# Sum of gathered expert outputs in two parts, and the second attention's projection and gate chain by halves of the rows

## What was changed

The sum of a pair is split. ScalarE puts the residual into PSUM with a copy (after a matmul of zeros has opened the bank), TensorE adds picks 0 to 2 when they are there, does other work, and adds pick 3 last; gathers of pick 3 count on other semaphores. The transposes of a pair come after the first part of the next pair's sum. The gate input of the first half is computed before the last pair's last pick, values and gate of the first half before the last transposes, the rest for the second half after them. ScalarE and VectorE follow in that order by halves; the scaling of the keys moves from ScalarE to VectorE.

```diff
--- before.py
+++ after.py
...
+        def gathered(t, k):
+            if k < TOP0 - 1:
+                return back_ld[t], 16 * (k + 1)
+            return scattered[t % TOP0], 16 * (NT + t // TOP0 + 1)
         def pair_bank(t):
...
+        Z_MM, KG_MM, K_MM, Q_MM = (1, 4), (2, 5), (3, 6), (7, 8)
         TURNED_IN = (0, 1, 0, 1)
...
                 if len(asked) >= 2:
-                    before, pick = asked[-2]
-                    pool.wait_ge(back_ld[before], 16 * (pick + 1))
+                    pool.wait_ge(*gathered(*asked[-2]))
                 asked.append((t, k))
...
                     out=BACK[t][:, k, :], out_offset=None, in_=yg,
-                    in_offset=bass.IndirectOffsetOnAxis(ap=packed[:, n:n + 1], axis=0)).then_inc(back_ld[t], 16)
+                    in_offset=bass.IndirectOffsetOnAxis(ap=packed[:, n:n + 1], axis=0)).then_inc(gathered(t, k)[0], 16)
...
+                for p in range(NT // 2):
+                    if p % 2 == 0:
+                        act.wait_ge(tiles_done, N + p // 2 + 1)
+                    act.activation(bank(4 + p), flat(XB[:, 2 * p:2 * p + 2, :]), ACT.Copy).then_inc(y_seeded, 1)
+            halves = [slice(hf * BANK, (hf + 1) * BANK) for hf in range(2)]
+            def z_copy(hf):
+                act.wait_ge(g_mm, Z_MM[hf])
+                act.activation(KGL[0:16, halves[hf]], bank(4 + hf)[0:16, :], ACT.Copy).then_inc(z_ready, 1)
+            def gate_abs(hf):
+                act.wait_ge(g_mm, KG_MM[hf])
+                act.activation(KGL[:, halves[hf]], bank(6 + hf), ACT.Abs, bias=bkg[:, 0:1]).then_inc(kg_abs, 1)
+            def gate_exp(hf):
+                act.wait_ge(kg_abs, hf + 1)
+                return ch.mark(act.activation(KGL[:, halves[hf]], KGL[:, halves[hf]], ACT.Exp, scale=-1.0))
+            def gate_ln(hf, exponent):
+                ch.need(exponent)
+                act.activation(KGL[:, halves[hf]], KGL[:, halves[hf]], ACT.Ln, bias=1.0).then_inc(kg_ln, 1)
+            def value_hi(k, b0, hf):
+                act.wait_ge(vt_mm, 2 * k + hf + 1)
+                act.activation(VTH[:, k, halves[hf]], bank(b0 + hf), ACT.Copy).then_inc(vt_hi, 1)
             def layernorm_pairs(dst, hi):
...
                                            scale=rstd[:, t:t + 1]).then_inc(x_act, 1)
+                    if p == 3:
+                        gate_abs(0)
                     act.wait_ge(tp_done, NT // 2 + p + 1)
...
                                    bank(p).rearrange("p (t k c) -> p t k c", t=2, k=KD), ACT.Copy).then_inc(hi_done, 1)
+                    if p == 2:
+                        z_copy(0)
...
-            for hf in range(2):
-                act.wait_ge(g_mm, hf + 1)
-                act.activation(KGL[0:16, hf * BANK:(hf + 1) * BANK], bank(4 + hf)[0:16, :], ACT.Copy).then_inc(z_ready, 1)
-            def value_hi(k, b0):
-                for hf in range(2):
-                    act.wait_ge(vt_mm, 2 * k + hf + 1)
-                    act.activation(VTH[:, k, hf * BANK:(hf + 1) * BANK], bank(b0 + hf), ACT.Copy).then_inc(vt_hi, 1)
-            value_hi(0, 0)
-            halves = [slice(hf * BANK, (hf + 1) * BANK) for hf in range(2)]
-            for hf in range(2):
-                act.wait_ge(g_mm, 3 + hf)
-                act.activation(KGL[:, halves[hf]], bank(6 + hf), ACT.Abs, bias=bkg[:, 0:1]).then_inc(kg_abs, 1)
-            for hf in range(2):
-                act.wait_ge(kg_abs, hf + 1)
-                exps = ch.mark(act.activation(KGL[:, halves[hf]], KGL[:, halves[hf]], ACT.Exp, scale=-1.0))
-            ch.need(exps)
-            for hf in range(2):
-                act.activation(KGL[:, halves[hf]], KGL[:, halves[hf]], ACT.Ln, bias=1.0).then_inc(kg_ln, 1)
-            for hf in range(2):
-                act.wait_ge(g_mm, 5 + hf)
-                act.activation(KT[:, hf * BANK:(hf + 1) * BANK], bank(2 + hf), ACT.Copy, scale=KSCALE).then_inc(k_ready, 1)
+            exponent = gate_exp(0)
+            value_hi(0, 0, 0)
+            z_copy(1)
+            gate_ln(0, exponent)
+            value_hi(0, 0, 1)
+            gate_abs(1)
+            exponent = gate_exp(1)
+            gate_ln(1, exponent)
             for hf in range(2):
...
             for hf in range(2):
-                act.wait_ge(g_mm, 7 + hf)
+                act.wait_ge(g_mm, Q_MM[hf])
                 act.activation(QT[:, hf * BANK:(hf + 1) * BANK], bank(4 + hf), ACT.Copy).then_inc(q_ready, 1)
-            value_hi(1, 6)
+            for hf in range(2):
+                value_hi(1, 6, hf)
             for p in range(NT // 2):
...
                     scale(p)
-                    if p > 0:
-                        low(p - 1)
-                low(NT // 2 - 1)
+                    if p < 2:
+                        low(p)
+                for p in (2, 3):
+                    low(p)
...
             halves = [slice(hf * BANK, (hf + 1) * BANK) for hf in range(2)]
-            for hf in range(2):
+            def gate_read(hf):
                 dve.wait_ge(kg_abs, hf + 1)
...
-            def value_lo(k, b0):
-                for hf in range(2):
-                    dve.wait_ge(vt_hi, 2 * k + hf + 1)
-                    c = slice(hf * BANK, (hf + 1) * BANK)
-                    dve.tensor_tensor(VTL[:, k, c], bank(b0 + hf), VTH[:, k, c].bitcast(F32), ALU.subtract
-                                      ).then_inc(vt_lo, 1)
-            value_lo(0, 0)
-            dve.wait_ge(g_read, 2)
-            for hf in range(2):
+            def key_read(hf):
+                dve.wait_ge(g_mm, K_MM[hf])
+                dve.tensor_scalar(KT[:, halves[hf]], bank(2 + hf), KSCALE, None, ALU.mult).then_inc(k_ready, 1)
+            def value_lo(k, b0, hf):
+                dve.wait_ge(vt_hi, 2 * k + hf + 1)
+                dve.tensor_tensor(VTL[:, k, halves[hf]], bank(b0 + hf), VTH[:, k, halves[hf]].bitcast(F32), ALU.subtract
+                                  ).then_inc(vt_lo, 1)
+            def log_sigmoid(hf):
+                dve.wait_ge(g_read, hf + 1)
                 dve.wait_ge(kg_ln, hf + 1)
...
                                          op1=ALU.subtract).then_inc(kg_log_sigmoid, 1)
+            gate_read(0)
+            key_read(0)
+            value_lo(0, 0, 0)
+            log_sigmoid(0)
+            value_lo(0, 0, 1)
+            gate_read(1)
+            key_read(1)
+            log_sigmoid(1)
             def kv_product(v):
...
                 if v == LATE_VALUES_AT:
-                    value_lo(1, 6)
+                    for hf in range(2):
+                        value_lo(1, 6, hf)
                 dve.wait_ge(d1_done, v + 1)
...
-            def sum_pair(p):
-                pe.wait_ge(diag_ready, 2 * TOP0 * (p + 1))
+            def sum_picks(p, picks):
                 for t in (2 * p, 2 * p + 1):
-                    pe.matmul(pair_bank(t), ident[:], XB[:, t, :], start=(t % 2 == 0), stop=False, skip_group_check=True)
-                    pe.wait_ge(back_ld[t], 16 * TOP0)
-                    for k in range(TOP0):
+                    pe.wait_ge(*gathered(t, picks[-1]))
+                    for k in picks:
                         ins = pe.matmul(pair_bank(t), DIAG[t, k], BACK[t][:, k, :], start=False, stop=(k == TOP0 - 1),
                                         skip_group_check=True)
-                ins.then_inc(pair_sum, 1)
+                return ins
+            def sum_first(p):
+                pe.wait_ge(diag_ready, 2 * TOP0 * (p + 1))
+                pe.wait_ge(y_seeded, p + 1)
+                sum_picks(p, range(TOP0 - 1))
+            def sum_last(p):
+                sum_picks(p, range(TOP0 - 1, TOP0)).then_inc(pair_sum, 1)
+            def turn_pair(p):
+                for t in (2 * p, 2 * p + 1):
+                    wait_x(pe, 1, t)
+                for t in range(2):
+                    for k in range(KD):
+                        ins = pe.transpose(bank(p)[:, (2 * t + k) * P:(2 * t + k + 1) * P],
+                                           XA[:, 2 * p + t, k * P:(k + 1) * P], ident[:])
+                ins.then_inc(tp_done, 1)
...
                     if t >= HALF:
-                        pe.wait_ge(y_seeded, t // 2 - 1)
+                        pe.wait_ge(y_seeded, NT // 2 + t // 2 - 1)
                     lhs = [(HTH[:, k, t * P:(t + 1) * P], HTL[:, k, t * P:(t + 1) * P]) for k in range(KD)]
...
                     if i < 2 * CHUNKS and c == 0:
-                        pe.wait_ge(y_seeded, 2 + (hf + 1) * NT // 4)
+                        pe.wait_ge(y_seeded, NT // 2 + 2 + (hf + 1) * NT // 4)
                     _, _, _, _, dh, dl = quad_slot(q)
...
+                for p in range(NT // 2):
+                    if p == 2:
+                        pe.wait_ge(y_evac, N)
+                    ins = pe.matmul(bank(4 + p), zb[:, 0:P], zb[:], start=True, stop=True, skip_group_check=True)
+                    if p % 2:
+                        ins.then_inc(tiles_done, 1)
             pe.wait_ge(ld_x, 16)
...
             sparse_pe()
```

(51 more changed lines are left out.)

## What the kernel has to compute

```python
# end of the first mixture: the weighted sum of each token's 4 picked outputs
sel = jnp.take_along_axis(out, top_idx[..., None], axis=2)
y = jnp.sum(sel * top_w[..., None], axis=2)
# residual and _layernorm over the 256 columns, then the second attention:
q = x @ Wq.T
k = x @ Wk.T * SCALE
kg = x @ Wkg1.T @ Wkg2.T + bkg2
v = x @ Wv.T
gproj = x @ Wg.T + bg
gk = jax.nn.log_sigmoid(heads(kg, dk)) / NORM
def step(S, inp):
    qt, kt, vt, gt = inp
    S = S * jnp.exp(gt)[..., None] + kt[..., None] * vt[..., None, :]
    ot = jnp.einsum('bhk,bhkv->bhv', qt, S)
    return (S, ot)
```

## The kernel as it stood

| what | before |
|---|---|
| median of 3 runs | 607.1 us |
| lowest, highest | 603.06, 619.09 us |
| the profiled execution's time | 604.37 us |
| its span | 602.6 us |
| granted TensorE clock, mean | 0.946 |
| TensorE matmul busy | 528.3 us (88%) |
| VectorE busy | 323.8 us (54%) |
| ScalarE busy | 229.3 us (38%) |
| GpSimd busy | 348.9 us (58%) |

### Profiler output for the unedited kernel

One profiled execution on the slowest core, in us unless ns is written; L12 is line 12 of the kernel. 1 busy time (PEld: TensorE's weight loads), 2 busy tenths in 40 slices (PEclk: granted clock), 3 DMA queues, 4 the chain that ended last, 5 costly groups with the idle time before them and its releaser, 6 DMA issues.

```text
span 602.6 us, 9569 instructions
## 1 busy us (share of the span) xinstructions
PE 528.3 (88%) x3047; PEld 429.2 (71%) x3047; DVE 323.8 (54%) x724; ACT 229.3 (38%) x537; POOL 348.9 (58%) x316
## 2 busy tenths in 40 slices
PE   7999986259998998777989767999999999999995
PEld 4666676149887887666646336778888888888884
DVE  4635687724665443324399987663342333343275
ACT  3545542325555774503521113473222222222234
POOL 3394022787998875552068855046748566598180
PEclk9979997669999998989999897999999999999998
DMA  8999892244776766521000025003542344243022
GB/s 253 367 387 385 302 338 96 100 153 159 228 227 216 206 199 184 152 83 40 1 1 1 0 56 181 1 1 90 129 106 79 104 125 128 63 129 119 26 71 70
DMA packets 72864, 83.69 MB, mean 139 GB/s; under 512 B 7617, under 2 KB 63698, under 8 KB 72818
## 3 DMA queue, kind: packets, MB, share of 16 engines
q1 hardware_dynamic: 33490, 38.90, 21.5%
q10 hardware_dynamic: 35968, 35.26, 17.6%
q0 software_dynamic: 3360, 8.93, 4.7%
HBM read 48.61 MB, written 34.47 MB: 138 GB/s over the span
## 4 chain that ended last, share of the span: by engine, by line
PE 60%; DVE 13%; DMA 9%; issue 4%; POOL 3%; ACT 2%; ACTq 1%; DVEq 0%; POOLq 0%
PE PS L1923 47%; DMA FA<-xg 4%; DMA FA<-yg,tix 4%; POOL xg L700 3%; DVE FA L1876 2%; DVE PS L1858 2%; PE PS L2311 2%; PE PS L2422 1%; PE PS L1998 1%; PE PS L2020 1%; PE PS L2335 1%; DVE HC L1349 1%; PE PS L2434 1%; PE PS L2147 1%; PE PS L1983 1%
## 5 line engine op out<-in xcount | busy, mean ns | idle before, releaser
L1923 PE MATMUL PS<-XH,EW 128*128 128x512 f32 x392 | 130.4, 396 | 0.2 <-DVE EW L1249 0.2
L1648 DVE TENSOR_TENSOR FA<-OGATE,PS 128x512 f32<-128x512 f32 x42 | 28.9, 687 | 109.5 <-ACT OGATE L1039 91.4
L1923 PEld LDWEIGHTS PS<-XH,EW 128*128 128x128 f32 x392 | 73.9, 189 | 16.2 <-DVE EW L1249 0.6
L1923 PE MATMUL PS<-EW,XH 128*128 (+2 forms) x252 | 77.1, 389 | 3.2 <-issue 1.8
L1923 PE MATMUL PS<-XL,EW 128*128 128x512 f32 x196 | 77.2, 394 | 0.0
L1039 ACT ACTIVATE OGATE<-PS 128x512 f32<-128x512 f32 x48 | 28.7, 598 | 124.5 <-PE PS L1923 124.5
L1923 PE MATMUL PS<-EW 128*128 128x256 f32 x288 | 62.9, 284 | 0.6 <-DVE W1L L1653 0.4
L817 POOL TENSOR_TENSOR FA<-FA,QT 128x1024 f32<-128x1024 f32 (+1 forms) x16 | 37.4, 2340 | 37.6 <-DVE FA L1876 37.6
L1923 PE MATMUL PS<-EW,W1L 128*128 128x256 f32 x192 | 54.3, 283 | 0.0
L1923 PEld LDWEIGHTS PS<-EW 128*128 128x128 f32 x288 | 49.3, 190 | 4.3 <-DVE W1L L1653 1.5
L1923 PEld LDWEIGHTS PS<-EW,XH 128*128 128x128 f32 x252 | 44.7, 197 | 8.2 <-issue 2.7
(11 more groups left out here) (394 smaller groups left out, 1209.4 us busy)
## 6 DMA issues: line engine op xcount, KB each, us to landing
xg<-EQ ACTq DMA_DIRECT2D x1, 16384.0 KB, 61.3
EG<-in_gateup SPq DMA_DIRECT2D x16, 448.0 KB, 4.1
yg<-EQ ACTq DMA_DIRECT2D x1, 6016.0 KB, 20.3
FA<-xg ACTq DMA_DIRECT2D x47, 128.0 KB, 2.6
yg<-FA ACTq DMA_DIRECT2D x47, 128.0 KB, 2.7
ED<-in_down SPq DMA_DIRECT2D x16, 224.0 KB, 4.4
EG<-in_gateup SPq DMA_DIRECT2D x16, 192.0 KB, 3.4
FA<-in_gateup SPq DMA_DIRECT2D x16, 192.0 KB, 3.2
```

Of the source, the lines that this page charges most:

```text
L1648: dve.tensor_tensor(mixed[:, i % MIXED, :], sil_t[:, i % 2, :], bank(step_bank(i) + 1), ALU.mult).then_inc(mixed_dve, 1)
L1923: ins = pe.matmul(o, l, r, start=start and i == 0, stop=stop and i == n - 1, skip_group_check=True)
```

## A guess before measuring

Where the change acts, latency was taken as the bound, not an engine's work. Savings of 2.0 (sum) and about 4.6 (projection) were put at about 6.7 us; 7.1 off the median 607.1 gave 600.0, range 594.0 to 606.0.

## Measured

Run time went down by 1.1%.

| what | before | after |
|---|---|---|
| median | 607.28 us (20 runs) | 603.0 us (20 runs) |
| lowest, highest | 603.06, 619.09 | 595.59, 607.86 |
| ratio, 95% interval | | 0.9887 (0.9860 to 0.9914) |
| the same kernel measured again | | 597.75 us (6 runs), ratio 0.9828 (0.9777 to 0.9879) |
| profiled execution, its span | 604.37, 602.6 | 596.99, 595.2 |

The account below looks back on a forecast made before the run.

Parts of the forecast that it names:

- The path from the last gather to the recurrence gets shorter by the work of the first half: Behind the last normalised tiles: first half's gate input, values and gate matmul leave; 8.1 to 9.3 us replace 13.9, saving about 4.6.
- a tighter order of ScalarE and VectorE: Projection and gate chain by halves: 0.6 us lost to these engines' order, already counted in the saving of about 4.6.
- The clock's dip in the projection stays: At 284 to 289 us the clock was 0.66 after thin activity; a dip of similar length was expected, somewhat earlier.
- Behind the last gather stand only the last picks, 2.0 us less: After the last landing: at most four instructions of 0.22 us, 0.9 in all; sum ends near 279.0, 2.0 earlier.
- The recurrence is bound by VectorE and hands the shift on: Recurrence behind the projection: VectorE busy 46.60 of 50.00 us, so the earlier start passes to everything after it.
- The sum: Whole kernel: savings of about 6.7 us in sum, range of terms 6 to 8; 7.1 taken off the median of 607.1.
- The gathers bound the stretch before: Before the last sum: gathers arrive two at a time; the last, issued at 275.30, takes 2.79 us, landing near 278.1.

## Review

### Why the prediction was right

The forecast was 600.0 us, 1.2% off, from a shorter sum (2.0) and a shorter projection (4.6). Measured were 603.0 and a ratio of 0.9887, 6.9 us; the second measurement gave 10.4, and the medians of all executions lie 4.3 apart. The main cause is that the projection and the gate chain go by halves, so that only the second half's work stands behind the last tiles: in the traces that is 6.2 of the 7.9 us by which the changed kernel reaches the steady part of the recurrence earlier after the last gather's issue. The whole times don't part the two causes: with the halves alone the kernel took 0.9933 (0.9903 to 0.9963) of before, with the split sum alone 0.9946 (0.9919 to 0.9972). The mechanism was right; that the sum of terms comes out so close is partly luck, since errors cancel.

- *The path from the last gather to the recurrence gets shorter by the work of the first half.* Right, and more than forecast. From the last normalised tiles to the first matmul that spreads values it took 13.91 us before and 7.78 after, 6.1 less where 4.6 was forecast. To VectorE's third product of the recurrence, from which it runs steadily, it took 22.57 and 16.38. Of these 6.2 us, 5.0 are the order of the work: with TensorE's wait of 2.68 us ahead of the last transposes filled with idle matmuls the old order took 21.42, so 1.15 to 1.2 are the clock. The prediction had also taken off 0.6 for a tighter order of ScalarE and VectorE; from the first spreading matmul to the third product it took 8.66 before and 8.60 after, so that loss wasn't there.
- *The clock's dip in the projection stays.* Wrong. TensorE now has the first half's values and gate to compute while the last tiles are normalised, and the granted clock in the projection was 1.00 in place of 0.66.
- *Behind the last gather stand only the last picks, 2.0 us less.* Right in kind. From the issue of the last gather to the statistics it was 5.76 before, 3.51 with the split alone (2.25 less), and 4.08 in the full change (1.7 less), where the first half's gate input, six matmuls in 1.40 us, stands ahead of the last picks. The prediction had put the gate input there without a price. Where the clock was lower around the last picks nothing of the gain was left: 5.79 in one execution of 606.26 us, and 6.15 with the first two picks of all pairs summed early, where the six matmuls took 2.56. What the kernel before takes at that clock no run shows.
- *The recurrence is bound by VectorE and hands the shift on.* Wrong for part of it. In four of the sixteen steps TensorE computes the output gate, which takes it 4.18 us a step where VectorE needs 3.44. Before the change VectorE waited once in these steps, 0.63; with the clock fallen at their start there were three such waits. A share of 46.60 busy in 50.00 hid that. In five of nine profiles with parts of the change the clock fell in this stage, just as these steps began, and it took 51.6 to 51.9 us; in the other four it stayed up, and it took 50.3 to 50.5. With extra matmuls in TensorE's waits there it took 50.31 and 50.50 in two profiles, too few to show that they prevent the fall.
- *The sum.* The prediction's terms make 6.6, it speaks of about 6.7 and a range of 6 to 8 where its terms give 6.0 to 7.2, and it takes 7.1 off without naming the rest. In the traces the full change is 7.9 us ahead at the third product (31.26 less 23.40): 1.7 for the sum, 5.0 for the halves and 1.2 for the clock. Less 1.5 in five of nine cases, 0.8, that is 7.0. That this meets the 6.9 of the ratio is no proof, since the ratio's interval alone is 5.2 to 8.5 us and the second measurement gave 10.4 (7.4 to 13.5). The profiled execution of the kernel before took 604.37 us, 3.0 under the median in that second comparison, so that the spans differ by 7.4 only.
- *The gathers bound the stretch before.* Right, and worth at least as much as the change. Allowing four under way in place of two sped up the issue from 1.5 to 1.26 us each over the last sixteen, and the kernel before took 0.9778 (0.9742 to 0.9815) of its time with that alone. There TensorE's sums, not the gathers, end the stretch, and the split wins nothing: from the first sum to the last statistics it took 18.2 us with whole sums and 19.6 with the change, 1.39 of which are the first half's gate input. With the change the chain there runs round through transposes, high and low parts and the next pair's statistics, in good part because VectorE was told to compute a pair's low part ahead of the next pair's statistics. The third product came 38.9 us after the first sum in place of 43.7, so 4.8 of the 7.9 are left.

With four gathers under way the changed kernel took 590.61 us (0.9772, 0.9711 to 0.9832) and the kernel before 594.68. The profiled spans, 587.5 and 592.2, agree with those 4.8 us, but the ratios don't tell the two apart. Whole sums with the halves and four gathers weren't tried; they would spare the last picks the gate input, but in the version with the halves alone, which computes it behind the last sum, the first spreading matmul came 1.5 us later after the last tiles than in the full change. The gathers' gain in the whole time, 13.5 us by the ratio, is over the 10.4 of the spans mainly because the profiled execution of the kernel before was 4.2 us faster than the median it is compared with (608.57). Open is what decides in which executions the clock falls in the recurrence.

### What to carry to other kernels

Where a stage is a chain of waits, price what an in-order engine is given to do ahead of the item that lands last, at the lower clock too: work put there to fill a wait delayed the statistics by 0.6 us at full clock, and took 2.56 us in place of 1.40 at the lower one. Before splitting the work behind a chain of transfers, look at how many are under way: two more in flight may be worth more than the reordering, and may leave nothing for it to win. And read a stage's bound step by step, since a mean busy share hid four steps in which another engine was the slower one.

### What the runs showed of the hardware

Idle matmuls in a wait of 2.68 us kept the granted clock at 1.00 where it had been 0.66. In one profile in which TensorE had less to do among the gathers the clock was 0.68 over 16 us in place of 1.00. The path was 1.2 us shorter and 2 us longer with that. An indirect gather of 128 KB takes GpSimd 0.95 us and another 0.30 before the next can go, and landed in a median of 2.8 us with two allowed under way and 2.9 to 3.0 with four.
